# The end of a program's block on one core: GpSimd's drain is left out

## What was changed

The block is opened with an option that leaves out the drain which POOL runs at the block's end. The drains of the other four engines, the meeting of the engines behind them, and SP's waits for the stores are as before.

```diff
-        block = ctx.enter_context(nc.Block())
+        block = ctx.enter_context(nc.Block(no_gpsimd_drain=True))
```

## The computation

```python
x = x + xattn(layernorm(x), ctx, ctx, Wq, bq, Wk, bk, Wv, bv, Wo, bo)   # (32, 128, 128), 16 heads of 8
h = layernorm(x).reshape(4096, 128)
expert = argmax(h @ Wr + br)                                            # 8 experts
for e in range(8):
    t = gelu(h @ W1[e] + b1[e])                                         # 512 wide
    t = gelu(t @ W2[e] + b2[e])                                         # 256 wide
    y = y + (expert == e) * (t @ W3[e] + b3[e])
return x + y.reshape(32, 128, 128)
```

## Where the time went without the edit

| what | before |
|---|---|
| time, median of 3 runs (lowest to highest) | 329.31 us (328.39 to 330.18) |
| the profiled execution's own time | 328.65 us |
| span of the profiled execution | 326.9 us |
| PE busy | 309.2 us (95%) |
| POOL busy | 212.7 us (65%) |
| ACT busy, DVE busy | 208.0 us (64%), 202.1 us (62%) |

### Profiler output for the unedited kernel

The page is one execution under the profiler, slowest core; times in us unless marked ns, Lnnn a source line. Parts: engine busy times, 40 slices in busy tenths (PEclk is TensorE's granted clock), DMA queues, the critical chain, the costliest instruction groups (busy, mean ns, idle before and its releaser), DMA issues.

```text
span 326.9 us, 11086 instructions
## 1 busy us (share of the span) xinstructions
PE 309.2 (95%) x3611; PEld 262.1 (80%) x3611; DVE 202.1 (62%) x654; ACT 208.0 (64%) x597; POOL 212.7 (65%) x355
## 2 busy tenths in 40 slices
PE   8899999999999999999998899999999999999990
PEld 8666767777777777777776789889999999999980
DVE  2757678688887888887797655375435353434310
ACT  2357777867777776867757655555666656565640
POOL 6695767849789989899763578667353535353441
PEclk9999999999999999999999999999999999999996
DMA  7999920000001010000111311323212122121100
GB/s 219 313 399 405 336 40 2 2 3 3 18 18 35 19 34 19 34 19 34 34 67 51 101 40 58 105 77 95 68 49 72 49 67 64 56 70 48 53 12 0
DMA packets 19165, 26.07 MB, mean 80 GB/s; under 512 B 3206, under 2 KB 14343, under 8 KB 19121
## 3 DMA queue, kind: packets, MB, share of 16 engines
q1 hardware_dynamic: 15616, 18.56, 18.2%
q0 software_dynamic: 2784, 6.45, 5.6%
q10 hardware_dynamic: 720, 0.48, 0.6%
HBM read 17.85 MB, written 7.95 MB: 79 GB/s over the span
## 4 chain that ended last, share of the span: by engine, by line
PE 85%; DVE 5%; issue 2%; DMA 2%; ACT 2%; POOL 1%; POOLq 1%; DVEq 0%; SPq 0%; ACTq 0%
PE bank L562 18%; PE bank L308 10%; PE bank L385 10%; PE bank L546 10%; PE bank L368 6%; PE bank L573 5%; PE bank L315 4%; PE bank L331 3%; PE bank L477 3%; PE bank L431 3%; PE bank L462 2%; PE bank L346 2%; PE bank L441 2%; PE bank L435 2%; DVE NM L767 2%
## 5 line engine op out<-in xcount | busy, mean ns | idle before, releaser
L767 DVE TENSOR_REDUCE NM<-bank 128x4 f32<-128x512 f32 x128 | 84.5, 675 | 20.5 <-PE bank L368 20.4
L619 ACT ACTIVATE Ex<-bank 128x512 f32<-128x512 f32 x128 | 70.5, 612 | 32.2 <-PE bank L315 32.2
L562 PE MATMUL bank<-H,W2s 128*128 128x128 f32 x624 | 76.5, 276 | 0.0
L1193 POOL DMA_INDIRECT out<-OUT,G x39 | 39.1, 1004 | 56.3 <-DVE OUT L1006 53.9
L562 PEld LDWEIGHTS bank<-H,W2s 128*128 128x128 f32 x624 | 72.7, 192 | 0.1
L990 DVE COPY Ws<-WAll 128x774 f32 x39 | 22.6, 579 | 63.8 <-PE bank L573 59.4
L725 ACT ACTIVATE H<-bank,Ws 128x128 f32<-128x128 f32 x78 | 28.7, 368 | 47.5 <-PE bank L562 47.5
L716 ACT ACTIVATE H<-bank,Ws 128x128 f32<-128x128 f32 x156 | 44.6, 369 | 5.3 <-PE bank L546 2.9
L546 PE MATMUL bank<-GT,Ws 128*128 128x128 f32 x312 | 41.7, 277 | 1.8 <-ACT GT L707 1.0
L1139 POOL DMA_INDIRECT scratch<-Rows,pos x32 | 33.8, 1055 | 12.2 <-DVE pos L851 6.7
L546 PEld LDWEIGHTS bank<-GT,Ws 128*128 128x128 f32 x312 | 37.9, 192 | 2.8 <-ACT GT L707 1.4
(11 more groups left out here) (119 smaller groups left out, 499.5 us busy)
## 6 DMA issues: line engine op xcount, KB each, us to landing
G<-scratch SPq DMA_DIRECT2D x39, 128.5 KB, 2.1
W2All<-in_w SPq DMA_DIRECT2D x8, 512.0 KB, 11.0
WAll<-in_wa SPq DMA_DIRECT2D x8, 387.0 KB, 10.4
Rows<-in_x SPq DMA_DIRECT2D x7, 256.0 KB, 5.8
ctxs<-in_ctxT SPq DMA_DIRECT2D x7, 256.0 KB, 6.0
scratch<-PadTile SPq DMA_DIRECT2D x9, 128.5 KB, 11.6
out<-OUT,G POOLq DMA_INDIRECT x39, 2.4
B<-in_b SPq DMA_DIRECT2D x1, 512.0 KB, 16.0
```

The source lines that it names most:

```text
L562: ins = mm(ps2[h][:, 0:P], W2s[:, u, f * D2 + h * P:f * D2 + (h + 1) * P], H1[:, u, f, :], start=(f == 0), stop=(f == 3))
L619: A(Ex[:, n % 2, t * 512:(t + 1) * 512], psT[t][:, :], ACT.Exp, scale=SCALE).then_inc(S["exp_done"], 1)
L767: V.tensor_reduce(NM[:, n % 2, 32 * t:32 * t + NJ], (psT[0], psT[1], psS[0], psS[1])[t][:, :].rearrange("p (a b) -> p a b", b=P), axis=AX. ...
L1193: G_.indirect_dma_start(out=out, out_offset=bass.IndirectOffsetOnAxis(ap=G[:, c % NG6, 2 * D:ROW].bitcast(I32), axis=0), in_=OUT[:, c % NU ...
```

## Forecast, written ahead of the run

TensorE was taken to bound the kernel almost to its end, with only POOL's drain holding the program for the last 4.6 us. 329.31 - 4.6 = 324.7 us; predicted 324.8 us, range 323.8 to 327.8.

## On the chip

The kernel now needs 1.3% less time.

The kernel without POOL's drain takes 324.29 us (median of 4 runs, 323.85 to 325.08) against 329.51 us of the kernel before in the same comparison (4 runs, 328.39 to 330.18). The ratio is 0.9867, 95% interval 0.9843 to 0.9891, so between 3.6 and 5.2 us are gone, 4.4 us by the ratio itself; the two medians differ by 5.2 us, at the upper edge of that. The profiled execution took 323.85 us, with a span of 322.1 us. Time less span is 323.85 - 322.1 = 1.75 us, and it was 328.65 - 326.9 = 1.75 us before: no more time is spent outside the span than with the drain.

The account below looks back on a forecast made before the run.

Parts of the forecast that it names:

- The path at the end: Behind the last tile: last sum, last store until 320.76 us, then POOL's drain to about 326.7; removing it saves 4.6 us.
- One reading in the forecast: At the block's end: SP waits 4.7 us there, against 2.2 us at most for a store just before.
- What the drain is: POOL's drain at the block's end: mostly a cost of its own, 5.9 us after the last store's generation.
- The strongest way to no gain: By program end the same work is done anyway; time about 329.3 us; chance of within 0.5%: 0.19.
- What remains: At the block's end: nothing added; SP's waits become last, the barrier's 17 ns semaphore events remain; end about 322.1 + 0.1 us.
- Everything earlier: Ahead of the block's end: nothing moves, since no tile, buffer or queue sees the drain.

## Looking back

### Why the prediction was right

The main cause of the measured outcome is POOL's drain itself. In the kernel before it held the end of the block for 4.7 us after SP, the last of the other engines, was through; without it SP waits 0.2 us there. With the drain alone put back into the changed kernel, it lasts the same 7.077 us and the time is that of the kernel before again (328.74 against 328.45 us, ratio 1.0004, interval 0.9981 to 1.0027).

- **The path at the end.** The prediction took the path to be the last sum, the last store and then POOL's drain, with the stores landed well before the drain was over, and read 4.6 us from the gap between SP's drain (322.1 us) and POOL's first semaphore event (326.7 us). That held: from the end of the last sum to the end of the span the profiled executions took 7.91 us before and 3.43 us after, 4.48 us less. The 0.1 us that are missing are the meeting: the forecast put it at 0.1 us behind the last engine's arrival, and it took 0.3 us, from SP's drain at 321.8 to the end of the span at 322.1. Over whole runs 4.4 us are gone (interval 3.6 to 5.2 us); 324.8 us was forecast and 324.29 us measured. That the two are within 0.5 us is in part luck, since single runs of the kernel after lie between 323.85 and 325.08 us. One reading in the forecast was wrong, without a part in its sum: SP's waits for the last stores were not 2.2 us at most, which belongs to earlier stores, but 2.7 us each for the last two, and 10.7 us for the one before.
- **What the drain is.** The prediction took it for mostly a cost of its own, since 5.9 us passed between the generation of the last store and the end of the drain, most of them with no store in flight. That is shown: when POOL first waits until every store has landed, the drain still takes 5.875 us. What the prediction did not see is what the cost goes with. It goes with neither the bytes nor the packets that were moved. It is 0.083 us per indirect DMA that POOL has issued since its last drain: 5.875 us for 71, 3.64 us for 44 at a drain in the middle, 2.27 us for the 27 behind that one, 0.183 us where none had been issued (0.1 us of them the rest of a memset), and 0.047 us for a second drain right behind the first.
- **The strongest way to no gain.** The feared case was that the drain's work is done in any case by the end of the program, so that the time stays at 329.3 us. It is not: the time less the span is 1.75 us before and 1.75 us after, and SP's wait of 4.7 us is down to 0.2 us. What settles the same state after the measured time, if anything does, no run shows.
- **What remains.** The prediction said that the change adds nothing and that the semaphore events of the meeting stay. That was a little off: without POOL's drain each engine has two semaphore events in place of the one that four of them had (only POOL had two). They take 17 to 51 ns each, and the run with the drain put back beside them shows no price (its tail is 7.85 us, before 7.91 us).
- **Everything earlier.** The prediction had no tile, buffer or queue feel the drain. The instructions of all five engines are the same ahead of the end, and the last sum begins at 318.38 us after against 318.70 us before; in the traces of this study it began between 318.00 and 319.86 us, so the difference is within the spread.

### What to carry to other kernels

At the end of a program, read which engine reaches the meeting last and what the others wait for; busy shares don't show it, since a drain isn't counted as busy time. A drain of GpSimd behind many indirect DMAs costs by their number (here 0.083 us each, 5.875 us for 71), even if all of them have landed. In this kernel SP already waits on the semaphores of every store, so the drain adds no order that the output needs, and it could be left out; what a program that runs afterwards would meet, no run here shows. Where the drain must stay, one more in the middle of the program shortens the one at the end (from 7.077 to 3.472 us here). Whether the one in the middle, 4.897 us long, held the tiles up is not settled: the last sum then began at 319.25 us, within the spread of 318.00 to 319.86 us.

### What the runs showed of the hardware

- The drain's price goes with the indirect DMAs issued since the last drain and not with what is in flight: 0.083 us each at 71 and at 44, 0.084 us at 27. It goes with neither bytes nor packets: the 44 moved 5.00 MB in 1920 packets, the 27 only 1.45 MB in 864.
- A drain's record covers what is left of its engine's older work. On POOL, 1.2 of the 7.077 us are the last store: 0.2 us before its generation and 0.97 us of generation (the drain takes 5.875 us where nothing is at work before it). The other engines' drains at the block's end look long too, 0.40 us on ACT and 0.33 us on DVE in the kernel after, but ACT's begins at 317.4 beside its last activation (from 317.43, 0.37 us) and DVE's at 318.4 beside the last sum (from 318.38, 0.29 us). The length of the record is not the length of the drain's own work.
- Where nothing is at work and nothing has been issued, a drain is short. Before the program's block (line 1262 of the kernel before) the five take:

```profile
L1262 ACTq DRAIN  x1: 8/8/8, 0.1 to 0.1; - x1
L1262 DVEq DRAIN  x1: 10/10/10, 0.2 to 0.2; - x1
L1262 SPq DRAIN  x1: 7/7/7, 0.2 to 0.2; - x1
L1262 PEldq DRAIN  x1: 8/8/8, 0.3 to 0.3; - x1
L1262 POOLq DRAIN  x1: 174/174/174, 0.3 to 0.3; - x1
```

Four take 7 to 10 ns. POOL's 174 ns include the rest of four memsets, the last of which begins at 0.37 us and takes 0.10 us; a second drain of POOL directly behind another took 47 ns.
